# The table prologue of a graph network kernel: straight-line code or loops on TensorE and ScalarE

### What is the reference?

```python
h = jnp.maximum(_layernorm(x, axis=-1), 0.0)
...
feat_all = jnp.einsum('ni,rhid->rnhd', inputs, conv_weights)
feat_src_e = feat_all[edge_type, edge_src]
feat_dst_e = feat_all[edge_type, edge_dst]
el = jnp.sum(feat_src_e * attn_l[edge_type], axis=-1)
er = jnp.sum(feat_dst_e * attn_r[edge_type], axis=-1)
e = jax.nn.leaky_relu(el + er, negative_slope=LEAKY_SLOPE)
m = jax.ops.segment_max(e, edge_dst, num_segments=N_NODES)
ex = jnp.exp(e - m[edge_dst])
denom = jax.ops.segment_sum(ex, edge_dst, num_segments=N_NODES)
alpha = ex / denom[edge_dst]
h = jax.ops.segment_sum(alpha[..., None] * feat_src_e, edge_dst, num_segments=N_NODES)
```

### Which lines change?

TensorE's prologue becomes a loop of 10 trips over 3 node tiles, ScalarE's one of 5 trips over 6 node tiles. Addresses and semaphore values that were constants are computed from the loop's counter. TensorE no longer reads `HT` itself: ScalarE copies each node tile (two copies of 128x128), two tiles ahead, into one of three slots `HTS` that lie where `ER` was, and TensorE waits for the copy through `tab_el`. ScalarE begins when `ER` has been read (`er_parts`), and its counts of a step stand half a step later among the table parts than before.

```diff
+        HTS = ER[:, 0:3 * D].rearrange("p (i c n) -> p i c n", i=3, c=2)
...
-            def counts(u):
-                if u:
-                    act.wait_ge(s("act_counts"), u)
-                act.wait_ge(s(f"rows{u % 2}_in1"), 32 * (u // 2 + 1))
+            def counts(w, r):
+                u, b = 10 * w + r, r % 2
+                act.wait_ge(s("act_counts"), u + 1)
+                act.wait_ge(s(f"rows{b}_in1"), 32 * (5 * w + r // 2 + 1))
...
             act.wait_ge(s("elr_done"), 2 * 4)
-            counted = 0
-            for t in range(NT):
-                i = t % 2
-                if t >= 2:
-                    act.wait_ge(s(f"stage_out{i}"), 16 * (t // 2))
-                act.activation(STAGE[:, i, :, D:RW], ELS[:, t, :]...)
-                for q in range(4):
-                    act.wait_ge(s("tab_ps"), 4 * t + q + 1)
-                    act.activation(STAGE[:, i, 2 * q:2 * q + 2, 0:D], PS[:, 4 + q, :]...)
-                    while counted < IT and 4 * NT * (counted - 1) <= (4 * t + q) * IT:
-                        counts(counted)
-                        counted += 1
...
+            act.wait_ge(s("dve_mark"), DVE_MARKS["er_parts"])
             for i in range(2):
+                act.activation(HTS[:, i, :, :], HT[:, :, i * P:(i + 1) * P], ACT.Copy).then_inc(s("tab_el"), 1)
+                act.sem_inc(s(f"stage_out{i}"), 16)
+            act.wait_ge(s("tab_el"), 2)
+            act.sem_inc(s("tab_el"), 1)
+            act.sem_inc(s("act_counts"), 1)
+            with act.Fori(0, NT // 6) as w:
+                step.enter(w, 10)
+                counted = 0
+                for j in range(6):
+                    t, i = 6 * w + j, j % 2
+                    for c in range(2):
+                        last = act.activation(HTS[:, (j + 2) % 3, c, :], BG[:, bass.ds(c * NPAD + (t + 2) * P, P)], ACT.Copy)
+                    last.then_inc(s("tab_el"), 1)
+                    act.wait_ge(s(f"stage_out{i}"), 16 * (3 * w + j // 2 + 1))
+                    act.activation(STAGE[:, i, :, D:RW], ...)
+                    for q in range(4):
+                        act.wait_ge(s("tab_ps"), 4 * t + q + 1)
+                        act.activation(STAGE[:, i, 2 * q:2 * q + 2, 0:D], ...)
+                        while counted < 10 and 24 * counted <= 10 * (4 * j + q) + 12:
+                            counts(w, counted)
+                            counted += 1
...
-            def table_part(t, q):
+            def table_part(t, i, q):
                 pe.wait_ge(s("tab_free"), 4 * t + q + 1)
+                if q == 0:
+                    pe.wait_ge(s("tab_el"), 2 * t + 1)
                 for c in range(2):
-                    last = pe.matmul(PS[:, 4 + q, :], HT[:, c, t * P:(t + 1) * P], WALL[:, c, q * 512:(q + 1) * 512],
+                    last = pe.matmul(PS[:, 4 + q, :], HTS[:, i, c, :], WALL[:, c, q * 512:(q + 1) * 512],
...
-            halves = 0
-            for n in range(4 * NT):
-                table_part(n // 4, n % 4)
-                if halves * 4 * NT <= n * 2 * IT:
-                    u, h = halves // 2, halves % 2
+            with pe.Fori(0, NT // 3) as w:
+                halves = 0
+                for n in range(12):
+                    table_part(3 * w + n // 4, n // 4, n % 4)
+                    if halves * 12 <= n * 10:
+                        u, h = 5 * w + halves // 2, halves % 2
                         if h == 0:
                             _, qs = nc.values_load_multi_w_load_instructions(
-                                QR[:, 10 * u:10 * u + 10], engines=[PE], ...)
+                                QR[:, bass.ds(10 * u, 10)], engines=[PE], ...)
+                        er_half(u, h, qs)
+                        halves += 1
```

More of the change, by code:

```diff
@@ L491, in _ @@
             for i in range(2):
-                sp.wait_ge(s(f"stage_out{i}"), 16 * NJ)
+                sp.wait_ge(s(f"stage_out{i}"), 16 * (NJ + 1))
         @block.gpsimd
@@ L548, in _ @@
             for i in range(2):
-                pool.wait_ge(s(f"stage_out{i}"), 16 * NJ)
+                pool.wait_ge(s(f"stage_out{i}"), 16 * (NJ + 1))
             def scatter_late(n):
@@ L590, in _ @@
             act.activation(B1C, B1C, ACT.Relu).then_inc(s("b1_relu"), 1)
-            def counts(u):
-                if u:
-                    act.wait_ge(s("act_counts"), u)
-                act.wait_ge(s(f"rows{u % 2}_in1"), 32 * (u // 2 + 1))
+            def counts(w, r):
+                u, b = 10 * w + r, r % 2
+                act.wait_ge(s("act_counts"), u + 1)
+                act.wait_ge(s(f"rows{b}_in1"), 32 * (5 * w + r // 2 + 1))
                 for k in range(CA):
-                    last = act.activation(DIFF[:, k, :], KEYR[:, u % 2, k, :], ACT.Abs, scale=-1.0,
-                                          bias=KEY0[:, CT * u + k:CT * u + k + 1])
+                    last = act.activation(DIFF[:, k, :], KEYR[:, b, k, :], ACT.Abs, scale=-1.0,
+                                          bias=KEY0[:, bass.ds(CT * u + k, 1)])
@@ L600, in counts @@
                 step(last)
                 for k in range(CA):
-                    n = CT * u + k
                     last = act.activation(DIFF[:, k, :], DIFF[:, k, :], ACT.Relu, scale=-1.0, bias=1.0,
-                                          accum_out=MULT0[:, n:n + 1])
+                                          accum_out=MULT0[:, bass.ds(CT * u + k, 1)])
                 last.then_inc(s("act_counts"), 1)
             act.wait_ge(s("elr_done"), 2 * 4)
-            counted = 0
-            for t in range(NT):
-                i = t % 2
-                if t >= 2:
-                    act.wait_ge(s(f"stage_out{i}"), 16 * (t // 2))
-                act.activation(STAGE[:, i, :, D:RW], ELS[:, t, :].rearrange("p (r h) -> p r h", r=R),
-                               ACT.Copy).then_inc(s("tab_el"), 1)
-                for q in range(4):
-                    act.wait_ge(s("tab_ps"), 4 * t + q + 1)
-                    act.activation(STAGE[:, i, 2 * q:2 * q + 2, 0:D], PS[:, 4 + q, :].rearrange("p (r n) -> p r n", r=2),
-                                   ACT.Copy).then_inc(s("tab_free"), 1)
-                    while counted < IT and 4 * NT * (counted - 1) <= (4 * t + q) * IT:
-                        counts(counted)
-                        counted += 1
-                act.wait_ge(s("tab_free"), 4 * t + 8)
-                act.wait_ge(s("tab_el"), t + 1)
-                act.dma_start(rows(feat_d, t), STAGE[:, i, :, :].rearrange("p r n -> p (r n)")).then_inc(s(f"stage_out{i}"), 16)
@@ L626, in _ @@
-            for i in range(2):
-                act.wait_ge(s(f"stage_out{i}"), 16 * NJ)
+            act.wait_ge(s("dve_mark"), DVE_MARKS["er_parts"])
+            for i in range(2):
+                act.activation(HTS[:, i, :, :], HT[:, :, i * P:(i + 1) * P], ACT.Copy).then_inc(s("tab_el"), 1)
[3 more added lines that the diff above has]
+            act.sem_inc(s("act_counts"), 1)
+            assert NT % 6 == 0 and IT * 6 == NT * 10
@@ new lines, in _ @@
+            with act.Fori(0, NT // 6) as w:
[7 more added lines that the diff above has]
+                    act.wait_ge(s(f"stage_out{i}"), 16 * (3 * w + j // 2 + 1))
+                    act.activation(STAGE[:, i, :, D:RW],
+                                   ELS[:, bass.ds(t, 1), :].rearrange("p o (r h) -> p (o r) h", r=R),
+                                   ACT.Copy).then_inc(s("tab_el"), 1)
+                    for q in range(4):
+                        act.wait_ge(s("tab_ps"), 4 * t + q + 1)
+                        act.activation(STAGE[:, i, 2 * q:2 * q + 2, 0:D],
+                                       PS[:, 4 + q, :].rearrange("p (r n) -> p r n", r=2),
+                                       ACT.Copy).then_inc(s("tab_free"), 1)
+                        while counted < 10 and 24 * counted <= 10 * (4 * j + q) + 12:
+                            counts(w, counted)
+                            counted += 1
+                    act.wait_ge(s("tab_free"), 4 * t + 8)
+                    act.wait_ge(s("tab_el"), 2 * t + 5)
+                    act.dma_start(rows(feat_d, t),
+                                  STAGE[:, i, :, :].rearrange("p r n -> p (r n)")).then_inc(s(f"stage_out{i}"), 16)
+                assert counted == 10
+                step.leave(NT // 6)
@@ L628, in _ @@
+            for i in range(2):
+                act.wait_ge(s(f"stage_out{i}"), 16 * (NJ + 1))
             act.wait_ge(s("cont_ready"), 1)
@@ L908, in _ @@
             pe.matmul(PS[:, 3, 0:T], ONES[0:1, :], BROW, start=True, stop=True).then_inc(s("pe_mark"), 1)
-            halves = 0
-            for n in range(4 * NT):
-                table_part(n // 4, n % 4)
-                if halves * 4 * NT <= n * 2 * IT:
-                    u, h = halves // 2, halves % 2
[L914 to L920, removed]
+            assert NT % 3 == 0 and IT * 3 == NT * 5
+            with pe.Fori(0, NT // 3) as w:
[4 more added lines that the diff above has]
```

(10 more changed lines are left out.)

### Where does the old version spend its time?

How to read it: one execution, slowest core, us unless ns; L and a number is a source line. 1 busy time by engine, 2 the same in 40 slices (tenths; PEclk the granted TensorE clock), 3 DMA queues, 4 the chain that set the end, 5 groups by cost and what they waited for, 6 DMA issues and landing times.

```text
span 3148.8 us, 48307 instructions
## 1 busy us (share of the span) xinstructions
PE 2828.4 (90%) x14984; PEld 1863.5 (59%) x14984; DVE 1823.7 (58%) x5022; ACT 1345.1 (43%) x4115; POOL 1004.2 (32%) x1048
## 2 busy tenths in 40 slices
PE   1789975999999999998879999799999999999998
PEld 1544434999989998886234444455555555545446
DVE  6577773788877887778054333355565555513334
ACT  1255544888788888873023000244444444400000
POOL 3077777777777777761000000000000000000000
PEclk6599996999999999995959999899999999999999
DMA  8977753433333333322924332300000000132232
GB/s 233 402 217 215 205 174 105 108 96 95 95 96 95 95 95 95 81 59 87 318 72 128 101 104 84 98 7 6 4 7 3 7 5 5 49 99 69 84 104 76
DMA packets 245034, 320.91 MB, mean 102 GB/s; under 512 B 121467, under 2 KB 162084, under 8 KB 240740
## 3 DMA queue, kind: packets, MB, share of 16 engines
q1 hardware_dynamic: 191412, 182.34, 20.4%
q0 software_dynamic: 49104, 104.11, 11.0%
q10 hardware_dynamic: 4320, 31.95, 2.6%
HBM read 240.69 MB, written 77.59 MB: 101 GB/s over the span
## 4 chain that ended last, share of the span: by engine, by line
PE 61%; DVE 11%; POOL 8%; issue 6%; ACT 6%; DMA 4%; DVEq 3%; SPq 1%; POOLq 0%
PE PS L1174 17%; PE PS L1019 15%; POOL a_d L525 7%; PE PS L985 6%; PE PS L960 6%; PE PS L998 5%; PE PS L843 4%; ACT BG L674 3%; DMA BG<-a_d 3%; DVE BG L1725 2%; DVEq L1604 2%; ACT SL L757 1%; POOL BG L534 1%; DVE AL L1812 1%; PE PS L1142 1%
## 5 line engine op out<-in xcount | busy, mean ns | idle before, releaser
L525 POOL DMA_INDIRECT a_d<-VAL,IDXS x499 | 488.0, 978 | 179.8 <-issue 147.2
L1174 PE MATMUL PS<-BG,SL 128*128 128x512 f32 (+1 forms) x1440 | 534.4, 526 | 12.2 <-ACT SL L757 12.2
L534 POOL DMA_INDIRECT BG<-feat_d,IDXST x500 | 481.1, 962 | 152.3 <-issue 116.0
L674 ACT ACTIVATE BG<-BG,SL 128x64 f32<-128x64 f32 x2000 | 513.6, 337 | 0.0
L1589 DVE TENSOR_TENSOR SUMS<-SUMS,PS 128x640 f32 x500 | 409.1, 818 | 169.4 <-PE PS L960 154.2
L566 POOL MEMSET BG<- 128x7680 f32 x1 | 6.5, 6499 | 1311.2 <-DVE MV L1856 1311.2
L1174 PEld LDWEIGHTS PS<-BG,SL 128*128 128x128 f32 x1440 | 273.5, 192 | 250.5 <-issue 222.4
L960 PE MATMUL PS<-OHB,BG 128*128 128x128 f32 x2000 | 332.8, 289 | 0.0
L998 PE MATMUL PS<-OHB,X 128*128 128x128 f32 x2000 | 313.1, 279 | 1.7 <-DVEq L1567 1.7
L998 PEld LDWEIGHTS PS<-OHB,X 128*128 128x128 f32 x2000 | 283.3, 193 | 14.0 <-issue 1.7
L985 PE MATMUL PS<-W1A,X 65*128 65x256 f32 x1000 | 271.2, 394 | 3.0 <-ACT X L648 0.9
(11 more groups left out here) (301 smaller groups left out, 4117.8 us busy)
## 6 DMA issues: line engine op xcount, KB each, us to landing
BG<-a_d SPq DMA_DIRECT2D x171, 256.0 KB, 4.2
AL<-a_d SPq DMA_DIRECT2D x137, 256.0 KB, 2.6
a_d<-BG POOLq DMA_DIRECT2D x30, 1088.0 KB, 40.2
feat_d<-SUMS ACTq DMA_DIRECT2D x30, 1040.0 KB, 5.5
BG<-rel_d SPq DMA_DIRECT2D x100, 160.0 KB
SL<-key_d SPq DMA_DIRECT2D x50, 320.0 KB
X<-in_edge_attr_dram SPq DMA_DIRECT2D x124, 128.0 KB
SUMS<-a_d SPq DMA_DIRECT2D x52, 256.0 KB, 2.6
```

The lines of the kernel that those rows point to most:

```text
L525: pool.indirect_dma_start(a_d.rearrange("n (w o) -> (n w) o", o=1), bass.IndirectOffsetOnAxis(ap=IDXS[:, t:t + 1], axis=0), VAL[:, t:t + 1 ...
L534: pool.indirect_dma_start(RING[:, t // NB % 3, t % NB, :], None, feat_d.rearrange("n (r d) -> (n r) d", r=R), bass.IndirectOffsetOnAxis(ap ...
L674: last = act.activation(m, m, ACT.Copy, scale=EXT[:, b % 2, k, 1 + q:2 + q])
L1174: last = pe.matmul(PS[:, to + q, 0:width], lhs[:, i, c, :], w[:, c, q * width:(q + 1) * width], start=(c == 0), stop=(c == kc - 1))
```

### What were the times without the change?

| what | value |
|---|---|
| time, median of 3 runs | 3156.48 us (3146.62 to 3156.49) |
| the profiled execution's own time | 3150.66 us |
| its span in the profile | 3148.8 us |
| mean granted TensorE clock, as a share of full speed | 0.938 |
| TensorE matmul busy | 2828.4 us (90%), 14984 instructions |
| VectorE busy | 1823.7 us (58%) |
| ScalarE busy | 1345.1 us (43%), 4115 instructions |
| GpSimd busy | 1004.2 us (32%) |
| scatters, L525 | 499, 978 ns each, 179.8 us idle before them, 147.2 of it "issue" |
| table products, L892 | 480 records of 623 ns, 236.7 us |

### What was predicted before the run?

The prediction took GpSimd's scatters and gathers to bound the changed stage. With 0 us removed, about 10 us added off the path and 0 to 2 us on it, it forecast 3155 us, range 3141 to 3168 us.

### Faster or slower?

Change in run time: +0.46%.

The changed kernel takes 3165.95 us (median of 10 runs, 3162.57 to 3170.21); the kernel before takes 3150.81 us (10 runs of the same chip, 3146.62 to 3156.49). The ratio is 1.0046, 95% interval 1.0036 to 1.0055: slower by about 15 us. Spans of the two profiled executions: 3165.2 us after, 3148.8 us before.

The account below looks back on a forecast made before the run.

Parts of the forecast that it names:

- the sum: Over the changed stage: 0 us removed, about 10 us added off the path, 0 to 2 us on it.
- the likeliest case: Whole kernel: time stays within 0.3% of the kernel before, chance 0.65.
- GpSimd sets the end: Where the change acts, GpSimd's scatters from 178.06 us until its first gather at 476.09 us bound it, not TensorE or ScalarE.
- ScalarE's extra copies and the later counts go into idle time: On ScalarE: two copies a tile, 0.3 us each, 18 us in all, and later counts fit into 103.6 us of key-row waits.
- The two early gaps of 7.09 and 5.00 us stay: TensorE's waits at 142 and 163 us, counted as staying; if they went, up to 7 us would be gained.
- 9 jumps back of TensorE, 5 us, and 5 us for the rest, all off the path: TensorE's new loop: jumps 5 us, the rest 5 us, all inside the 20 us before GpSimd needs its results.
- the 20 us to spare: At the stage's end: TensorE done between 450 and 460 us, some 20 us before GpSimd needs table and er values.
- The strongest way to a slower end: TensorE's jumps and computed waits total 35 us, it falls behind GpSimd, gathers start about 15 us later: 3171 us.

### Why was the prediction wrong?

The forecast was no change, 3155 us with a range of 3141 to 3168; the kernel became 15 us slower (3165.95 against 3150.81 us, ratio 1.0046, 1.0036 to 1.0055). The time lies inside the range, near its end, but only because the range was wide: the sum had nothing in it that could give 15 us, and the likeliest case was wrong.

**The main cause.** ScalarE's loop of 5 trips jumps back 4 times, and each time ScalarE stands still 5.9 to 6.0 us, 23.8 us in all, because the code of its body (253 built instructions, waits and register work included) is fetched again: 20 packets of instructions in 184 to 430 us, one of them inside each pause. With one instruction at the loop's head that announces the branch, everything else unchanged, the pauses fell to 1.1 us, the queue that carries instructions carried 1 packet and not 20, and the kernel took 3153.29 us (beside it the kernel before took 3150.31 us). With ScalarE's part as straight-line code, and the copies, the later counts and TensorE's loop kept, it took 3153.46 us. The wait for code is 4.9 us of each pause, by the difference of 6.00 and 1.11 us at the same jump.

**How the pauses reach the end.** The first count of a trip stands behind the jump. VectorE needs it for the next values (it waits 23.9 us for ScalarE, before 2.1 us), GpSimd needs the values for its scatters (20.6 us, before 0.7 us), and its gathers begin only behind the scatters: at 490.97 us, before at 476.09 us. What decides is the pace. For the ten times five values of one trip GpSimd needs 63.5 us; they came in 61.6 us before and come in 68.0 us now, so that each of the four pauses makes GpSimd wait about 5 us. The sum closes: 19.9 us of new waits, 2.0 us later start of the scatters (154.36 against 152.41 us), less 4.4 us of smaller gaps between scatters (74.2 against 78.6 us) and less a scatter of 3.89 us in the kernel before, where others take 0.96 us, leaves 14.6 us of the 14.9 us. With the first count of each trip moved in front of the jump, and pauses of some 27 us in all still on ScalarE, GpSimd's wait fell to 9.0 us and the time to 3154.07 us.

**Point by point.**

- "GpSimd sets the end": right for the kernel before, and its first gather still is what the end hangs on: it moved by 14.9 us and the time by 15.1 us. But in the changed kernel GpSimd no longer goes at its own pace; the values that reach it through ScalarE and VectorE set it.
- "ScalarE's extra copies and the later counts go into idle time": right within what the runs can tell. The copies took 0.30 us each, as estimated (60 of them, median 302 ns). ScalarE's waits for key rows fell from 103.6 to 12.5 us, and with these changes in place but ScalarE's code straight the time was 3153.46 us (ratio 1.0009, 0.9999 to 1.0020).
- "The two early gaps of 7.09 and 5.00 us stay": right, they are 7.24 and 5.23 us.
- "9 jumps back of TensorE, 5 us, and 5 us for the rest, all off the path": the size was never measured by itself. TensorE's jumps show no pause of their own: around one of them the records read

```profile
243.70 1.98 PE L911 MATMUL PS<-SUMS,BG 128*128 128x512 f32 x4
...
245.94 1.95 PE L911 MATMUL PS<-SUMS,BG 128*128 128x512 f32 x4
```

  with er products between and no idle time ahead of the second, the first product of a trip. Alone the loop is hidden. Beside ScalarE's pauses it isn't: with TensorE's code straight and ScalarE's loop kept the time was 3160.68 us, 5.3 us less than with both by the medians.
- **The step that failed: only TensorE's jumps were counted.** The sum had no term for the 4 jumps of ScalarE's loop, though the change makes two loops; it had 0 to 2 us on the path. The term measures 23.8 us of pauses. The evidence for cheap jumps came from another engine (TensorE, in the dense layers, no issue gap above 0.5 us), and says nothing of a long body on ScalarE.
- **The second step: the 20 us to spare.** That TensorE was done some 20 us before GpSimd's gathers was true of the end of the stage only. GpSimd takes five values every 6.35 us all through it, and before the change they were ready only 1.6 us ahead of its scatter at 216.15 us. At its own pace it makes up no more than the 1.9 us a trip by which the values came faster. So each pause of 6 us finds it with little in hand: 10.4 us of its waits fall between 200 and 310 us, where the first two pauses are, and 10.2 us behind that, where the other two are.
- The strongest way to a slower end had the right kind of cause on the wrong engine: 35 us of jumps and computed waits on TensorE, less 20 us to spare, 15 us at the gathers, 3171 us. Measured were 23.8 us on ScalarE and 14.9 us at the gathers. That both come to 15 us is chance: the measured ones are four waits of about 5 us, with nothing taken off for the end of the stage.

What stays open: TensorE's granted clock was 0.92 in the mean in each of three stretches of 68 us (184 to 388 us) and not 1.00, and its table products took 253.4 us and not 236.7; no run changed the clock alone, so its share in the 5.3 us that come back with TensorE's code straight isn't known. With the announcement and with ScalarE's code straight the medians stay 3 us above the kernel before, which the intervals (1.0000 to 1.0022 and 0.9999 to 1.0020) hardly tell from nothing. Nor is it known from which length ScalarE fetches again: a body of 173 built instructions did not, at two places in the code, one of 253 did, with its head always at about the same place.

### What carries over to other kernels?

When straight-line code becomes a loop, put a term into the sum for each engine that gets one: the number of jumps back times the pause, and take the pause from an "issue" gap in front of the body's first line, on the same engine and with a body as long. If the body can't be short, announce the branch at the head of the loop (here 1.1 us a jump and not 6.0); and move what other engines wait for next from behind the jump to in front of it, which here gave back nearly as much with the pauses still there. Time to spare is to be read at the jump and not from the stage's end: from how far the consumer is behind there, and from what the producer's trip takes beside the consumer's (here 61.6 and 63.5 us, so under 2 us of room a trip).

### What was not expected of the hardware?

ScalarE stood still 6.0 us at a jump back with 253 built instructions in the body and 1.1 us with 173, behind the same 1040 KB store; about 0.7 us of either stands there without a jump too. Where the head of the short body was put, at 0 or at 100, made no difference (1.10 and 1.11 us). The looped long body brought in more code than the same work as a straight line (20 instruction packets in 246 us against 6), and only the loop waited for it. A body of 271 built instructions on TensorE shows no pause (none before the product at 245.94 us, the first of a trip); a second queue for instructions, which carried 13 packets in these 246 us before, carried none with TensorE's loop, and 11 with TensorE's code straight again. With the branch announced, the longer body on ScalarE was not fetched again at each jump (1 instruction packet in 246 us against 20), and its pauses were 1.1 us. How the announcement brings this about no run shows.
